# Experts' numbers carried in registers over a rolled loop, and three accumulators in a fixed order in place of two

## What was changed

TensorE no longer reads the expert's number of a tile again at the start of a round: the last three numbers of a round are kept in three registers, and each number is read once, one tile ahead. The scatters go to three accumulators in the order 0, 1, 2, 0, 1, 2, 0, 1 over the eight tiles of a round, and a scatter waits for the last one on the same accumulator (two or three tiles back; five for tile 2). The third accumulator is set to zero in attention's spans, and at the end loaded into the room of the down weights and added by a second addition per block.

```diff
--- before.py
+++ after.py
@@ -49,6 +49,8 @@
 SETS = 2
 HEADROWS = 32
 WD_PARTS = 4
+ACCS = 3
+ACC_OF = (0, 1, 2, 0, 1, 2, 0, 1)
 IDENT_LINK, HBLOCK_LINK, EPS_LINK, HSRC_LINK = 2, 5, 6, 7
 
 ROUTE_LINKS = 19
@@ -71,7 +73,7 @@
 
     rows_d = nc.dram_tensor("rows_d", [NROWS, ROW], F32)
     x2nT_d = nc.dram_tensor("x2nT_d", [P, KD, T], F32)
-    acc_d = [nc.dram_tensor(f"acc{n}_d", [T + P, D], F32) for n in range(2)]
+    acc_d = [nc.dram_tensor(f"acc{n}_d", [T + P, D], F32) for n in range(ACCS)]
 
     with ExitStack() as ctx:
         def sb(name, shape, dt=F32, stack=ctx):
@@ -416,6 +418,8 @@
                 few = E // NSPAN
                 sp.dma_start(g["rows_d"][bass.ds(i * (few * REGION), few * REGION), :].rearrange(
                     "(e r) d -> r e d", r=REGION)[0:P], bc(pad_row[:], 1, few)).then_inc(g["padded"], 16)
+                sp.dma_start(acc_d[2][bass.ds(i * (T // NSPAN), T // NSPAN), :].rearrange("(t p) d -> p t d", p=P),
+                             bc(zeros[:], 1, T // NSPAN // P)).then_inc(zeroed, 16)
 
             def next_input(j):
                 for b in range(B):
@@ -444,7 +448,7 @@
                       .then_inc(x2nT_stored[b], 16)
 
             sp.wait_ge(consts_made, 1)
-            for n in range(2):
+            for n in range(ACCS):
 
                 sp.dma_start(acc_d[n][T:T + P, :], zeros[:]).then_inc(zeroed, 16)
             late_rows = acc_d[0][(NBLK - LATE) * SP_TOK:T, :].rearrange("(t p) d -> p t d", p=P)
@@ -461,7 +465,7 @@
             sp.dma_start(g["xs0"][:], x2nT_d[:, :, 0:SP_TOK]).then_inc(g["xs_loaded"][0], 16)
             one_span(NSPAN - 1, False, True)
             sp.wait_ge(gu_loaded, 16 * 4 * NSPAN)
-            sp.wait_ge(zeroed, 48)
+            sp.wait_ge(zeroed, 16 * (ACCS + 1 + NSPAN))
             sp.wait_ge(g["padded"], 16 * (NSPAN + 1))
             for b in range(B):
                 sp.wait_ge(x2_stored[b], FREE + 16 * NSPAN)
@@ -1454,6 +1458,8 @@
             return room[:, taken_room - n:taken_room]
 
         s0, s1 = ([piece(4 * D).rearrange("p (t d) -> p t d", t=4) for _ in range(NBLK)] for _ in range(2))
+        s2 = [wd[:].rearrange("p e k d -> p (e k d)")[:, 4 * D * k:4 * D * (k + 1)].rearrange("p (t d) -> p t d", t=4)
+              for k in range(NBLK)]
         sig = [piece(SP_TOK) for _ in range(2)]
         hs = [[piece(SP_TOK) for _ in FT] for _ in blocks]
 
@@ -1510,7 +1516,7 @@
                     return dram[k * SP_TOK + t0 * P:k * SP_TOK + t1 * P, :].rearrange("(t p) d -> p t d", p=P)
 
                 def load_sums(k):
-                    for n, dst in enumerate((s0, s1)):
+                    for n, dst in enumerate((s0, s1, s2)):
                         sp.dma_start(dst[k], rows_of(acc_d[n], k)).then_inc(sums_loaded[k % SUMS], 16)
 
                 def store_sum(k):
@@ -1548,11 +1554,12 @@
                     for s in range(UNROLL):
 
                         z = s % SLOTS
-                        if not (first and s < 2):
-                            apart(pool, added[(s - 2) % SLOTS], 16 * held(*off(r, s, -2)) + 16, passed)
+                        gap = next(n for n in range(1, UNROLL) if ACC_OF[(s - n) % UNROLL] == ACC_OF[s])
+                        if not (first and s < gap):
+                            apart(pool, added[(s - gap) % SLOTS], 16 * held(*off(r, s, -gap)) + 16, passed)
                         apart(pool, ye_made[s % 2], use(r, s) + 1, passed)
                         pool.indirect_dma_start(
-                            acc_d[s % 2][:, :],
+                            acc_d[ACC_OF[s]][:, :],
                             bass.IndirectOffsetOnAxis(ap=token[s][:], axis=0),
                             ye[z][:], None, compute_op=ALU.add).then_inc(added[z], 16)
 
@@ -1649,8 +1656,10 @@
                       .then_inc(hs_made[q], 1)
 
                 def add_accs(k):
-                    dve.wait_ge(sums_loaded[k % SUMS], 32 * (k // SUMS) + 32)
-                    return nc.vector.tensor_tensor(s0[k], s0[k], s1[k], ALU.add)
+                    dve.wait_ge(sums_loaded[k % SUMS], 16 * ACCS * (k // SUMS + 1))
+                    nc.vector.tensor_tensor(s0[k], s0[k], s1[k], ALU.add).then_inc(accs_added, 1)
+                    dve.wait_ge(accs_added, k + 1 + max(0, k - (NBLK - LATE)))
+                    return nc.vector.tensor_tensor(s0[k], s0[k], s2[k], ALU.add)
 
                 def whole_sum(k):
                     add_accs(k).then_inc(so_made, 1)
@@ -1659,7 +1668,7 @@
                     i, s = blocks[m]
                     k = 2 * i + s
                     add_accs(k).then_inc(accs_added, 1)
-                    dve.wait_ge(accs_added, m + 1)
+                    dve.wait_ge(accs_added, NBLK - LATE + 2 * m + 2)
                     for half in range(2):
                         dve.wait_ge(late_y, 2 * m + half + 1)
                         part = s0[k][:, 2 * half:2 * half + 2, :]
@@ -1771,20 +1780,23 @@
                 def one_round(r, first=False, last=False):
 
                     known = {}
+                    if not first:
+                        for n, t in enumerate((-2, -1, 0)):
+                            known[t] = pe.snap(carried[n], min_val=0, max_val=E - 1)
                     for s in range(UNROLL + 2 * last):
                         if s >= UNROLL:
                             late_gate_up(0, s - UNROLL)
                         if not last or s < UNROLL - 1:
                             turn_rows(*off(r, s, 1))
                         if s < UNROLL:
-                            if s == 0:
+                            if first and s == 0:
                                 known[s] = expert_of(r, s)
                             gate_up(r, s, known[s])
                         done = off(r, s, -2)
-                        if s < 2 and not first:
-                            known[s - 2] = expert_of(*done)
-                        if s + 1 < UNROLL:
+                        if s + 1 < UNROLL or (s + 1 == UNROLL and not last):
                             known[s + 1] = expert_of(r, s + 1)
+                            if s + 1 >= UNROLL - 2:
+                                pe.reg_mov(carried[s + 3 - UNROLL], known[s + 1])
                         if s <= UNROLL and not (first and s == 0):
                             turn_hidden(*off(r, s, -1))
                         if s - 2 in known:
@@ -1792,6 +1804,7 @@
                             if s % 2:
                                 down_rest((s - 2) % UNROLL, known[s - 3])
 
+                carried = [pe.alloc_register(f"carried{n}") for n in range(3)]
                 turn_rows(0, 0)
                 one_round(0, first=True)
                 with pe.Fori(1, ROUNDS - 1) as r:
```

## The computation

```python
    x = x + attn(layernorm(x))
    h = layernorm(x).reshape(-1, 256)          # T = 4096 tokens
    ...                                        # six experts of each token, with their weights: combine (T, 32)
    g = jnp.einsum('th,ehm->etm', h, gate_w)   # m = 176
    u = jnp.einsum('th,ehm->etm', h, up_w)
    eo = jnp.einsum('etm,emh->eth', jax.nn.silu(g) * u, down_w)
    routed = jnp.einsum('te,eth->th', combine, eo)
    shared = jax.nn.silu(h @ sh_gate_w) * (h @ sh_up_w) @ sh_down_w
    return x + routed + shared
```

## Where the time went without the edit

| what | value |
|---|---|
| median of 3 runs (lowest, highest) | 1112.04 us (1107.74, 1113.71) |
| the profiled execution's own time, its span | 1109.98 us, 1108.2 us |
| mean granted TensorE clock | 0.988 of full speed |
| busy: PE (matmul), DVE (VectorE) | 1043.2 us (94%), 570.4 us (51%) |
| busy: ACT (ScalarE), POOL (GpSimd) | 395.5 us (36%), 543.3 us (49%) |
| DMA over the span | 151.93 MB, mean 137 GB/s |

### One profiled run, no edit

The page is one execution under the profiler, slowest core; times in us unless marked ns, Lnnn a source line. Parts: engine busy times, 40 slices in busy tenths (PEclk is TensorE's granted clock), DMA queues, the critical chain, the costliest instruction groups (busy, mean ns, idle before and its releaser), DMA issues.

```text
span 1108.2 us, 24433 instructions
## 1 busy us (share of the span) xinstructions
PE 1043.2 (94%) x6148; PEld 691.9 (62%) x6149; DVE 570.4 (51%) x1860; ACT 395.5 (36%) x1018; POOL 543.3 (49%) x448
## 2 busy tenths in 40 slices
PE   7999999999999699799999999999999999999998
PEld 7777776776776355565556556556556556556645
DVE  3567657667675463244444444444444444444435
ACT  3353544544524211033333333333333333333310
POOL 2000734635537177046656565655555655656610
PEclk9999999999999799999999999999999999999999
DMA  8132735737537289447667767666667666667678
GB/s 243 56 103 60 222 127 162 216 111 194 168 100 235 73 239 256 140 87 114 114 104 114 114 105 114 113 106 111 114 105 115 111 105 112 114 105 115 94 202 288
DMA packets 147457, 151.93 MB, mean 137 GB/s; under 512 B 15360, under 2 KB 139232, under 8 KB 147424
## 3 DMA queue, kind: packets, MB, share of 16 engines
q0 software_dynamic: 41472, 54.65, 31.5%
q1 hardware_dynamic: 98624, 89.95, 28.0%
q10 hardware_dynamic: 7328, 6.90, 2.4%
HBM read 75.44 MB, written 76.01 MB: 137 GB/s over the span
## 4 chain that ended last, share of the span: by engine, by line
PE 55%; issue 2%; DVE 0%; ACT 0%
PE pb L1706 25%; PE pb L1715 9%; PE pb L1720 6%; PE pb L1694 6%; PE pb L1732 4%; PE pb L1750 3%; PE pb L1765 2%; PE pb L1723 0%; DVE wgu L1648 0%; DVE wgu L1666 0%; DVE wgu L1645 0%; DVE ye L1607 0%; ACT xeT L1568 0%
## 5 line engine op out<-in xcount | busy, mean ns | idle before, releaser
L1554 POOL DMA_INDIRECT acc_d<-ye,token x224 | 349.5, 1560 | 268.7 <-DVE ye L1607 170.8
L1706 PE MATMUL pb<-wgu,xeT 128*128 x896 | 306.8, 465 | 2.8 <-issue 2.6
L257 POOL DMA_INDIRECT rows_d<-xp,slots x192 | 186.6, 972 | 223.9 <-issue 153.6
L1706 PEld LDWEIGHTS pb<-wgu,xeT 128*128 128x128 f32 x896 | 153.9, 192 | 53.7 <-issue 5.1
L1618 DVE COPY token<-xp 128x1 uint32<-128x1 uint32 x224 | 34.4, 154 | 292.9 <-ACT sg L1583 292.9
L1568 ACT ACTIVATE xeT<-pb 128x256 f32<-128x256 f32 x224 | 86.0, 384 | 166.8 <-PE pb L1694 166.0
L1583 ACT ACTIVATE sg<-pb 128x177 f32<-128x177 f32 x224 | 71.7, 320 | 188.7 <-PE pb L1706 188.7
L1715 PE MATMUL pb<-wd,hT 128*128 x448 | 138.1, 390 | 0.0
L942 PE MATMUL pg<-xnT,wqk 128*128 128x256 f32 x512 | 118.0, 382 | 0.0
L1623 DVE SCALAR_TENSOR_TENSOR hp<-hg,sg,pb 128x176 f32<-128x176 f32 x336 | 103.1, 335 | 8.0
L942 PEld LDWEIGHTS pg<-xnT,wqk 128*128 128x128 f32 x512 | 95.0, 190 | 16.9 <-issue 5.2
(11 more groups left out here) (207 smaller groups left out, 1167.0 us busy)
## 6 DMA issues: line engine op xcount, KB each, us to landing
xp<-rows_d SPq DMA_DIRECT2D x224, 128.5 KB, 2.5
wgu<-acc_d SPq DMA_DIRECT2D x16, 512.0 KB, 8.1
wgu<-in_L_ffn_gate_w SPq DMA_DIRECT2D x16, 352.0 KB
wgu<-in_L_ffn_up_w SPq DMA_DIRECT2D x16, 352.0 KB
wd<-in_L_ffn_down_w SPq DMA_DIRECT2D x112, 48.0 KB
rows_d<-pad_row SPq DMA_DIRECT2D x8, 514.0 KB, 11.1
xt<-in_L_attn_x SPq DMA_DIRECT2D x16, 256.0 KB, 3.4
xr<-in_L_attn_x SPq DMA_DIRECT2D x16, 256.0 KB, 3.7
```

What stands on the lines that cost most here:

```text
L257: pool.indirect_dma_start(R["rows_d"][:, :], bass.IndirectOffsetOnAxis(ap=R["slots"][:, p, b * ST + t, k:k + 1], axis=0), R["xp"][p][b][:, ...
L1554: pool.indirect_dma_start(acc_d[s % 2][:, :], bass.IndirectOffsetOnAxis(ap=token[s][:], axis=0), ye[z][:], None, compute_op=ALU.add).then_ ...
L1706: ins = nc.tensor.matmul(pb[:, 2 + p, 0:WIDE], xeT[p][:, k, :], wgu[:, bass.ds(e, 1), k, :].rearrange("p o c -> p (o c)"), start=(k == 0), ...
```

## On the chip

New time over old: 0.9713, so faster.

| what | before | after |
|---|---|---|
| median of the runs | 1112.57 us (4 runs) | 1079.83 us (4 runs, 1077.92 to 1081.31) |
| ratio, 95% interval | | 0.9713 (0.9679 to 0.9747) |
| the profiled execution's own time, its span | 1109.98, 1108.2 us | 1080.95, 1079.2 us |
| busy: PE, DVE | 1043.2, 570.4 us | 1028.0 (95%), 578.0 us (54%) |
| DMA over the span | 151.93 MB, 137 GB/s | 160.45 MB, 149 GB/s |

The kernel is 2.9% faster.

What follows compares the result with a forecast made beforehand. The prediction took TensorE's instruction order to bound the kernel where the change acts. From 1112 us it took 28 for round starts, added 1 for zeros and 11 for the end: 1096 us, range 1083 to 1112.

Steps and rivals of the forecast that it cites:

- TensorE's order bounds the loop, and its reads at a round's start are what it loses: In the loop, TensorE's instruction order sets the time; unhidden repeated reads make a round start take 1.28 us more.
- Of 1.28 us lost at a round's start, 1.0 to 1.1 us goes, 28 us in all: Removing TensorE's repeated reads saves 1.0 to 1.1 of 1.28 us at each of 27 round starts, about 28 us.
- The third accumulator lets GpSimd follow: In the loop, scatters wait for the third one back, so GpSimd should follow the quicker rounds; no size given.
- The end costs 11 us: At the end, six more loads (3.1 MB, 10.4 us) and one more addition, less the slack, cost about 11 us.
- The zeros cost attention 1 us: During attention, writing the third accumulator's 4 MB of zeros costs 1 us.
- The other side: the loss is the branch, not the reads, 1118 us: At round starts, branch and refetch cost the time, not reads: loop gives 8 us, end costs 14, 1118 us.

## Looking back

### Why the prediction was wrong in size

The forecast was 1096 us, from 1083 us up; measured were 1079.83 us.

The main cause of the outcome is TensorE's reads of experts' numbers at the start of each round. With the registers alone, and two accumulators, the kernel took 1072.37 us, a ratio of 0.9664 (0.9637 to 0.969) to the kernel before, against 0.9713 for the whole change; the loop was 34.5 us shorter. The third accumulator alone gave 1.0057: it takes 4.1 us from the loop and adds 8.8 us at the end. The whole change is a gain of 38.4 us in the loop less 9.0 us at the end and 0.45 us ahead of the loop, 29.0 us between the profiled executions and 32.7 us between the medians.

- *TensorE's order bounds the loop, and its reads at a round's start are what it loses.* Right. After the change 25 of 26 rounds take 19.19 us in the mean, four times the 4.80 us of a pair of tiles, and the waits put down to "issue" before the transposes of hidden rows are gone (18.1 us before). The forecast's count of three reads for the first two tiles was wrong: the kernel before reads five numbers around the first two products of a round, one ahead of the first and two behind each, where elsewhere it reads one behind each.
- *Of 1.28 us lost at a round's start, 1.0 to 1.1 us goes, 28 us in all.* This step failed, in both factors. The 1.28 us came from a single round of 20.48 us, the shortest of all; over 23 rounds the mean was 20.79 us, a loss of 1.59 us over four pairs. And 0.2 us was held back for the loop's branch and the register copies, where all rounds but the first after the change show nothing left over. Measured with the registers alone: 34.5 us, 1.28 us for each of 27 round starts. That this equals the 1.28 us of the one round is chance. Even the 38.4 us of the whole change is less than 27 times 1.59 us, for two rounds do not share in it: up to the second round's start the loop took 21.83 us after and 20.81 before, and from there to the third round's start 20.98 and 20.63 us. Why is open.
- *The third accumulator lets GpSimd follow.* Right in kind, but it had no term in the sum. With registers and only two accumulators GpSimd waited 66 times for a landing and the loop took 556.87 us; with three it waited 5 times and the loop took 552.98 us. It is worth 3.9 us, a tenth of the loop's gain, not a condition for it. With the 34.5 us this makes the loop's 38.4 us, 10 us more than forecast, of the 16 us by which the time lies below the forecast.
- *The end costs 11 us.* Mechanism right, the size 2 us too large: 9.0 us. With the third accumulator not read back the end was 48.90 us, as before the change (48.95 us), so its eight loads and eight additions are all of that cost; the two were not taken away apart. The trace puts the load first: block 5's addition waited 3.19 us for it, and the last products start behind that block's two additions. The rate of 301 GB/s behind the forecast was the mean of a stretch whose last 10 us move little; while the loads run it is 370 GB/s, by which six loads of 3.1 MB take an estimated 8.5 us, not 10.4. The sum had no term for the clock: the last 24 products took 8.47 us in place of 7.13, with a granted clock of 0.50 (1.2 GHz) for 6 us of that, where before the change it was 0.50 for 2 us and 0.72 for 2 more.
- *The zeros cost attention 1 us.* Not shown. The loop starts 0.45 us later after the change, but over the runs with the zeros it starts between 466.05 and 470.20 us, and without them at 467.15 and 467.87 us. (The forecast read DMA at 2 to 7 tenths there; one slice is at 1.)
- *The other side: the loss is the branch, not the reads, 1118 us.* Did not happen. With the branch still there, three copies and three moves of registers added, the timeline shows no loss in 25 of 26 rounds.
- The terms as measured add up to the profiled executions' 29.0 us; the medians lie 3.7 us further apart, within the spread of single executions (1107.74 to 1113.71 us before).

Which read costs how much: the table has, in us, by how much the first tile of a round (2.12 us from its transpose of rows to the next where nothing is lost), the second tile (2.68 us) and the whole round (19.19 us) are longer, each the mean of 25 rounds of one execution.

| kernel | first tile | second tile | round |
|---|---|---|---|
| changed, one read more behind the first product | 0.19 | 0.00 | 0.19 |
| changed, one read more ahead of the first product | 0.37 | 0.00 | 0.37 |
| changed, one read more behind the first and one behind the second | 0.19 | 0.53 | 0.72 |
| three accumulators, all reads as before | 0.83 | 0.52 | 1.35 |
| before | 1.00 | 0.58 | 1.58 |

A read put back behind the second product costs the same with or without the one ahead of the first product (0.53 and 0.52 us). At the first tile the costs do not add up: 0.19 and 0.37 us alone, 0.83 us together. An explanation that fits is that the reads share a reserve: the products queued ahead hide a large part of one read, and what comes after finds the reserve used up and costs in full. It is not shown: the second product's read was never put back alone, and the queue's length was not measured. Nor was the branch ever taken out, so it may draw on the same reserve without being seen. The Trainium skill says in "Perfetto Trace Analysis", section "Sequencer Loop", that a sequencer pushes engine instructions into a queue and executes control instructions itself; the traces agree, in that reads run unseen behind 1.35 us of products in the middle of a round and show once they pile up. Why one round of the kernel before lost more than another (20.48 to 21.65 us) stays open. It is not chance alone: from the fourth round on the two longest are the same, the 16th and the 24th, in the kernel before (21.65 and 21.56 us), with all reads and three accumulators (21.10 and 21.08 us), and with two reads put back (20.37 and 20.36 us), while in the changed kernel they take 19.18 and 19.19 us.

Why a scatter waits for the one before it on its accumulator at all: the Trainium skill, "DMA: Bandwidth & Descriptors", section "Rules for kernel authors", says that an accumulating DMA reads its destination and writes it later, so that another write in between is lost, and asks for a wait on the earlier one's semaphore. No run here tries it without. What the traces show is the price: a landing 3.8 to 3.9 us after the issue in the median. With the registers and two accumulators, two scatters took (901.00 − 881.45) / 4 = 4.89 us late in the loop, from the scatter at 881.45 us to that four pairs on, where TensorE needs 4.80 us for a pair of tiles, so two accumulators nearly hide it, and not quite.

### What to carry to other kernels

Count what a loop's head loses as the mean over many iterations, against a pattern from the middle of one, and don't price it by the idle times on record: here 18.1 us of marked waits stood for 34.5 us that the reads cost, since the engine loses ahead of and after each mark as well, and not every late product has one. A number that a rolled loop needs again in its next iteration is better carried in a register than read anew, where the engine's order sets the time; the branch showed no cost here. And when two changes come in one, price each alone: the third accumulator cost 9.0 us and gave 3.9, so at this pace of tiles the registers alone are probably the faster kernel (0.9664 against 0.9713, each beside its own runs of the kernel before, with intervals that overlap slightly).

### What the runs showed of the hardware

- One extra read of a number from SBUF into a register behind a round's first product of 1.35 us cost TensorE 0.19 us in the mean; a further one behind the second product cost 0.53 us; one ahead of the first product 0.37 us, and together with the one behind it 0.83 us. The costs of reads don't add up one by one.
- A loop's branch on TensorE, with three register copies, left no mark in a stream of matmuls: in 25 of 26 rounds after the change the tiles took 2.12 and 2.68 us across it, as elsewhere.
- An indirect scatter with addition of 128 rows of 1 KB took 1.56 us of GpSimd and landed 3.8 us after its issue in the kernel before (3.6 to 4.5); two accumulators in turn held a pace of 4.89 us for two tiles late in the loop, a little over the 4.80 us that TensorE needed.
- At the end after the change TensorE was busy for 1.50 of the 4 us from 1061.20 on, and its granted clock was 0.50, the lower level of 1.2 GHz, from 1067.20 to 1073.20 us. The mean over the end was 0.88, where it was 0.93 before, and the same 128 matmuls were busy for 47.00 us in place of 43.47.
